# Folding the score bias into the query weights, and unread TensorE matmuls in the gaps of an audio-tower kernel

**Profiler page.** How to read it: one execution, slowest core, us unless ns; L and a number is a source line. 1 busy time by engine, 2 the same in 40 slices (tenths; PEclk the granted TensorE clock), 3 DMA queues, 4 the chain that set the end, 5 groups by cost and what they waited for, 6 DMA issues and landing times.

```text
span 9559.3 us, 144038 instructions
## 1 busy us (share of the span) xinstructions
PE 7853.4 (82%) x31102; PEld 5639.0 (59%) x31102; DVE 7186.2 (75%) x38086; ACT 5584.4 (58%) x10056; POOL 7068.6 (74%) x7318
## 2 busy tenths in 40 slices
PE   8788787888878789887888878898887888778752
PEld 6556565666656566565666656566565666456530
DVE  3677777878787777878778787777878778777665
ACT  3546555666656566565666656666565666556532
POOL 0777777777777777777777777777777777777777
PEclk7888888999989899898999989899898999889875
DMA  0334445455555545555455554545555455554543
GB/s 28 106 106 131 131 135 155 149 142 148 151 153 151 143 148 152 148 153 148 149 149 146 154 147 148 153 144 149 146 148 157 146 147 148 145 145 135 140 129 101
DMA packets 983194, 1339.44 MB, mean 140 GB/s; under 512 B 599121, under 2 KB 730578, under 8 KB 967570
## 3 DMA queue, kind: packets, MB, share of 16 engines
q0 software_dynamic: 350208, 956.77, 34.7%
q1 hardware_dynamic: 632082, 373.03, 13.6%
HBM read 1203.41 MB, written 126.62 MB: 139 GB/s over the span
## 4 chain that ended last, share of the span: by engine, by line
PE 31%; POOL 25%; DVE 15%; issue 12%; ACT 5%; DMA 1%; DVEq 0%; POOLq 0%; ACTq 0%
POOL ring L487 25%; PE bank_a L559 5%; PE bank_c L559 4%; DVE ring L1379 3%; PE bank_u L680 3%; PE bank_d L701 3%; PE bank_s L646 2%; PE bank_d L719 2%; PE bank_c L591 2%; PE bank_b L571 1%; PE bank_d L709 1%; PE bank_a L600 1%; PE bank_b L600 1%; DVE half_u L1215 1%; DVE half L1210 1%
## 5 line engine op out<-in xcount | busy, mean ns | idle before, releaser
L487 POOL DMA_INDIRECT ring<-in_experts,expert x7296 | 7066.1, 968 | 2477.2 <-issue 2398.8
L1379 DVE CUSTOM_DVE_ANT_0 ring<-ring,tok 128x128 f32<-128x128 f32 x7296 | 1614.0, 285 | 449.2 <-DMA ring<-in_experts,expert 431.6
L680 PE MATMUL bank_u<-ring,ident 128*128 128x512 f32 x1824 | 1085.6, 685 | 186.9 <-ACT ring L948 136.8
L948 ACT ACTIVATE ring<-ring,val 128x128 f32<-128x128 f32 x3648 | 1147.7, 390 | 57.6 <-DVE val L1393 51.5
L1402 DVE SCALAR_TENSOR_TENSOR acc<-ring,val,acc 128x128 f32<-128x128 f32 x3192 | 902.8, 345 | 14.5 <-DVE val L1393 2.4
L701 PE MATMUL bank_d<-dense_q,down 128*128 128x256 f32 x1792 | 607.9, 471 | 363.9 <-DVE dense_acc L1336 278.7
L939 ACT ACTIVATE gelu<-dot 128x16 f32<-128x16 f32 x456 | 98.4, 216 | 1311.9 <-DVE dot L1379 1311.0
L559 PE MATMUL bank_a<-h,dw 128*128 128x256 f32 x3584 | 859.2, 392 | 4.8 <-issue 4.8
L559 PE MATMUL bank_c<-h,dw 128*128 128x256 f32 x3584 | 815.9, 378 | 0.0
L709 PE MATMUL bank_d<-gate,up 128*128 128x256 f32 x1792 | 549.4, 435 | 266.9 <-DVE gate L1324 266.8
L559 PEld LDWEIGHTS bank_a<-h,dw 128*128 128x128 f32 x3584 | 670.2, 193 | 153.4 <-issue 65.8
(11 more groups left out here) (199 smaller groups left out, 15300.0 us busy)
## 6 DMA issues: line engine op xcount, KB each, us to landing
ring<-in_experts,expert POOLq DMA_INDIRECT x7296
masks_d<-staged SPq DMA_DIRECT2D x112, 1024.0 KB
mask<-masks_d SPq DMA_DIRECT2D x224, 512.0 KB
down<-in_down_t SPq DMA_DIRECT2D x448, 128.0 KB
up<-in_up_b SPq DMA_DIRECT2D x448, 128.0 KB
out<-outt SPq DMA_DIRECT2D x114, 64.0 KB
xin<-in_x SPq DMA_DIRECT2D x32, 200.0 KB
w<-in_w SPq DMA_DIRECT2D x2, 1536.0 KB
```

Of the source, the lines that this page charges most:

```text
L487: pool.indirect_dma_start(ring[:, slot % RING, k, :], None, t["experts"], bass.IndirectOffsetOnAxis(ap=expert[:, g % 2, col:col + 1], axis=0),
L680: mm(bank_u[:, :].rearrange("p (k d) -> p k d", d=DIM), ident[:, :], ring[:, slot % RING, ON_DVE:TOPK, DIM:2 * DIM], start=(head == 0), st ...
L948: last = activate(up_row, up_row, ACT.Copy, scale=val[:, pair % 2, col:col + 1])
L1379: last = v.tensor_tensor_reduce(ring[:, r, k, 0:DIM], ring[:, r, k, 0:DIM], tok[:, g % 2, 0:DIM], 1.0, 0.0, ALU.mult, ALU.add, d[:, col:co ...
```

**Timings so far.**

- time, median of 3 runs: 9582.17 us (9568.53 to 9589.08)
- the profiled execution: 9561.05 us, span 9559.3 us
- TensorE busy, mean granted clock: 7853.4 us (82%), 0.878
- VectorE busy: 7186.2 us (75%)
- ScalarE busy: 5584.4 us (58%)
- GpSimd busy: 7068.6 us (74%)

**Task.**

```python
h = tok(x)                      # embedding, 8 conv/MLP layers, LN: 32 sequences of 512 x 128
h = h + attention(layernorm(h)) # linear attention, 8 heads, elu(q)+1, elu(k)+1
# product-key mixture: layernorm(h) is q_tok
qh = (q_tok @ Wq.T + bq).reshape(-1, H, 2, HALF)               # H=8, HALF=64
sub_scores = jnp.einsum('nhcf,hcef->nhce', qh, keys)           # 128 scores for each of 16 lists
s, idx = jax.lax.top_k(sub_scores, 8)
...                             # 8 of the 64 pairs for each head -> indices, best_s
x = jax.nn.gelu(jnp.einsum('nd,nhkd->nhk', q_tok, w_down[indices]))
out = jnp.einsum('nhk,nhkd->nd', x * softmax(best_s), w_up[indices])
h = h + out
```

**Change tried.**

- Before the score weights are made, VectorE adds to every row of `ffn_wq` one constant, (bias - sum of the row) / 128, so that the row's sum is the bias. The scores are then taken from `qs` = `qc` + 1, written by ScalarE once for each sequence; `next_s` is the copy for the dense tiles. The bias matmul, `score_b` and the split in three parts are gone. The score weights are made in the prologue's stages 4 to 7, not 1 to 4.
- TensorE runs `keep_busy` matmuls (128 x 384 float32, results never read): 6 before `kv` and 2 before `attn_out` in an attention stage; in a cycle without a front 3, 1 and 1, and 2 more after a cycle with a second dense piece. In the first cycle without a front TensorE also waits until the last norm is written.

```diff
@@ keep_busy
+            def keep_busy(spare, times):
+                for _ in range(times):
+                    mm(spare[:, 0:INTER], ident[:, :], w1[:, 0, :], start=True, stop=True)
@@ make_score_w
-                if c:
-                    pe.wait_ge(score_w_copied, c)
+                if c == 0:
+                    pe.wait_ge(bias_folded, 1)
+                if c >= 2:
+                    pe.wait_ge(score_w_copied, c - 1)
                 for i in range(4):
                     hc = 4 * c + i
-                    mm(bank_s[0][:, i * NKEY:(i + 1) * NKEY], fwq_s[:, hc, :], keys_s[:, hc, :],
-                       start=True, stop=True)
-                    last = mm(bank_s[1][0:3, i * NKEY:(i + 1) * NKEY], fbq_s[:, hc:hc + 1].broadcast_to([HALF, 3]),
-                              keys_s[:, hc, :], start=True, stop=True)
+                    last = mm(bank_s[c % 2][:, i * NKEY:(i + 1) * NKEY], fwq_s[:, hc, :], keys_s[:, hc, :],
+                              start=True, stop=True)
@@ scores
                 mm(bank_s[place % 2][:, :], src[:, of * P:(of + 1) * P], score_w[:, c * CHUNK:(c + 1) * CHUNK],
-                   start=True, stop=False)
-                mm(bank_s[place % 2][:, :], ones_b[:, :], score_b[:, c * CHUNK:(c + 1) * CHUNK],
-                   start=False, stop=True).then_inc(scored, 1)
+                   start=True, stop=True).then_inc(scored, 1)
@@ TensorE, cycle
                 begun = c > 0 or plan.burst
+                idle = st is None and not (plan.last and c < AHEAD)
...
+                if idle and plan.front.get(c - 1, (0, 0))[1] == STAGES - 1:
+                    pe.wait_ge(normed, at(17, (q * QUAD + plan.front[c - 1][0]) * 2 * LNS + 2 * LNS))
+                if idle and c - 1 in plan.second:
+                    keep_busy(bank_a, 2)
                 second_done(q, plan, c - 1)
...
                 if st == ATTN_AT:
+                    keep_busy(bank_b, 6)
                     kv(m)
+                if idle:
+                    keep_busy(bank_a, 3)
                 dense_begun(q, plan, c)
...
                     spread_den(m)
+                    keep_busy(bank_b, 2)
                     attn_out(m)
+                if idle:
+                    keep_busy(bank_a, 1)
                 dense_done(q, plan, c)
                 if st in MLP_AT:
                     project(m, MLP_AT[st])
+                if idle:
+                    keep_busy(bank_a, 1)
                 second_begun(q, plan, c)
@@ ScalarE
+            def shift_query(m):
+                act_e.wait_ge(normed, at(17, m * 2 * LNS + 2 * LNS))
+                activate(qs[:, :], qc[:, :], ACT.Identity, bias=ones[:, 0:1]).then_inc(shifted_q, 1)
@@ VectorE
-            def split_bias(r):
...
+            def fold_bias():
+                dve.wait_ge(loaded, 16 * len(LOADS))
+                after(step(v.tensor_reduce(fold_sum[:, :], fwq_s, AX.X, ALU.add)))
+                after(step(v.tensor_tensor(fold_add[:, :], fbq_s, fold_sum[:, :], ALU.subtract)))
+                after(step(v.tensor_scalar(fold_add[:, :], fold_add[:, :], 1.0 / DIM, None, ALU.mult)))
+                v.tensor_tensor(fwq_s, fwq_s, fold_add[:, :].unsqueeze(2).broadcast_to([HALF, 2 * PH, DIM]), ALU.add)\
+                    .then_inc(bias_folded, 1)
```

More of the change, by code:

```diff
@@ L55 @@
 TURN_AT = 1
+FOLD_AT = 3
 assert GSLOTS % RING == 0 and LISTS % 2 == 0
@@ L190, in build @@
         score_w = sb("score_w", [P, 2 * PH * NKEY])
-        score_b = sb("score_b", [3, 2 * PH * NKEY], BF16)
-        ones_b = sb("ones_b", [3, P], BF16)
+        fold_sum = sb("fold_sum", [HALF, 2 * PH])
+        fold_add = sb("fold_add", [HALF, 2 * PH])
         kv_b = sb("kv_b", [P, 2 * DIM])
@@ L214, in build @@
         qc = sb("qc", [P, SEQ])
+        qs = sb("qs", [P, SEQ])
         q_exp, q_num, q_elu = hb, xhat, hin
@@ L254, in build @@
         next_q = sb("next_q", [P, GROUP])
+        next_s = sb("next_s", [P, GROUP])
         next_h = sb("next_h", [P, GROUP])
@@ L286, in build @@
         fbq_s = stage[0:HALF, 4928:4928 + 2 * PH]
-        bias_s = stage[0:3, 5120:7168]
-        part_s = stage[0:3, 7168:8192].bitcast(BF16)
         row_b = stage[0:1, 8192:8192 + 2 * DIM]
@@ L302, in build @@
             "emb_made", "emb_copied", "ln_b_made", "ln_b_read", "kv_b_copied"))
-        conv_ready, w1_ready, score_w_made, score_w_copied, score_b_ready = map(sem, (
-            "conv_ready", "w1_ready", "score_w_made", "score_w_copied", "score_b_ready"))
+        conv_ready, w1_ready, score_w_made, score_w_copied, bias_folded = map(sem, (
+            "conv_ready", "w1_ready", "score_w_made", "score_w_copied", "bias_folded"))
         x_loaded = sem("x_loaded")
@@ L334, in build @@
             "end_ready", "end_turned", "end_copied", "end_stored"))
+        shifted_q = sem("shifted_q")
         passed, end_placed = sem("passed"), sem("end_placed")
@@ L655, in next_scores @@
                     if ch == 0 and i == 0:
-                        pe.wait_ge(normed, at(17, (q * QUAD + b) * 2 * LNS + 2 * LNS))
+                        pe.wait_ge(shifted_q, at(68, q * QUAD + (b + 1)))
                     if ch == TURN_AT + 1:
                         pe.wait_ge(tok_ready, at(24, q * GTILES + (g + 2)))
-                    scores(q, i, qc, ch, place + CHUNKS)
+                    scores(q, i, qs, ch, place + CHUNKS)
                 if c in plan.extra:
@@ L663, in next_scores @@
                         pe.wait_ge(dense_copied, at(25, q * 2 + (d + 1)))
-                    scores(q, d, next_q, ch, place + CHUNKS)
+                    scores(q, d, next_s, ch, place + CHUNKS)
             def turn(q, i, place):
@@ L830, in _ @@
                 centre(0, k)
-                if 1 <= k <= CHUNKS:
-                    make_score_w(k - 1)
+                if FOLD_AT < k <= FOLD_AT + CHUNKS:
+                    make_score_w(k - FOLD_AT - 1)
                 variance(0, k)
@@ L847, in _ @@
             pe.wait_ge(score_w_copied, CHUNKS)
[L848 to L851, removed]
+            pe.wait_ge(shifted_q, 1)
+            scores(0, 0, qs, 0, 0)
+            scores(0, 0, qs, 1, 1)
             turn(0, 0, 2)
             pe.wait_ge(tok_ready, 2)
-            scores(0, 0, qc, 2, 2)
-            scores(0, 0, qc, 3, 3)
+            scores(0, 0, qs, 2, 2)
+            scores(0, 0, qs, 3, 3)
             next_scores(0, head_plan, 0)
@@ L877, in copy_score_w @@
                 act_e.wait_ge(score_w_made, c + 1)
-                activate(score_w[:, c * CHUNK:(c + 1) * CHUNK], bank_s[0][:, :], ACT.Copy)
-                activate(bias_s[:, c * CHUNK:(c + 1) * CHUNK], bank_s[1][0:3, :], ACT.Copy)\
+                activate(score_w[:, c * CHUNK:(c + 1) * CHUNK], bank_s[c % 2][:, :], ACT.Copy)\
                     .then_inc(score_w_copied, 1)
@@ L1029, in cycle @@
                     affine_of(m, k)
+                if k == LN_PEER:
+                    shift_query(m)
                 if st in MLP_AT:
@@ L1049, in _ @@
                     affine_of(0, k)
+                if k == LN_PEER:
+                    shift_query(0)
                 if k == 0:
@@ L1054, in _ @@
                     gelus(0, k - 1)
-                if 1 <= k <= CHUNKS:
-                    copy_score_w(k - 1)
+                if FOLD_AT < k <= FOLD_AT + CHUNKS:
+                    copy_score_w(k - FOLD_AT - 1)
                 if k == LN_ATTN:
@@ L1351, in keep_dense @@
                 step(v.tensor_copy(next_h[:, d * P:(d + 1) * P], h2[:, cols]))
-                dve.wait_ge(normed, at(17, (q * QUAD + plan.dense[d]) * 2 * LNS + 2 * LNS))
-                v.tensor_copy(next_q[:, d * P:(d + 1) * P], qc[:, cols]).then_inc(dense_copied, 1)
+                dve.wait_ge(shifted_q, at(68, q * QUAD + (plan.dense[d] + 1)))
+                step(v.tensor_copy(next_q[:, d * P:(d + 1) * P], qc[:, cols]))
+                v.tensor_copy(next_s[:, d * P:(d + 1) * P], qs[:, cols]).then_inc(dense_copied, 1)
             def change_group(q, plan):
@@ L1530, in cycles @@
                     change_group(q, plan)
-            step(v.memset(ones_b[:, :], 1.0))
             after(step(v.tensor_scalar(bq_one[:, :], vecs[:, 4:5], 1.0, None, ALU.add)))
@@ L1544, in _ @@
                     scale_w1(k)
+                if k == FOLD_AT:
+                    fold_bias()
                 if 1 <= k <= LAYERS:
                     add_mlp(0, k - 1)
[L1547 to L1552, removed]
                 if k == LN_ATTN:
```

**Estimate beforehand.** GpSimd's chain of gathers was taken to bound the kernel; 9582 us less 20 to 25, from waits and prologue less a few microseconds for late attention, gave 9560 us, range 9520 to 9600.

**Effect.** The kernel now needs 0.52% less time.

| | before | after |
|---|---|---|
| time, median | 9582.96 us (4 runs, 9568.53 to 9589.08) | 9528.19 us (4 runs, 9523.07 to 9532.29) |
| ratio | | 0.9948, 95% interval 0.9936 to 0.9959 |
| the profiled execution | 9561.05 us | 9532.29 us |
| TensorE busy, mean granted clock | 7853.4 us, 0.878 | 7921.6 us, 0.911 |
| VectorE, ScalarE, GpSimd busy | 7186.2, 5584.4, 7068.6 us | 7192.1, 5596.1, 7081.0 us |

The kernel is 55 us (0.5%) faster; 9560 was predicted. The profiled execution of before was shorter than all its other runs and that of after was the longest of its four, so the pair of profiles shows 29 us of the 55.

The account below looks back on a forecast made before the run.

Parts of the forecast that it names:

- The bound: Whole kernel: GpSimd's chain of 7296 gathers at 1.25 us, not TensorE, sets the time, 9120 of 9320 us.
- The waits: GpSimd at L680, largest right behind an attention stage: about 33 us real, 15 to 25 given back.
- The failed step: Layer cycles: TensorE gets shorter, but GpSimd doesn't wait for it there, so nothing is gained.
- both causes: Cycles behind an attention stage: a bias matmul of 0.4 to 0.6 us per score removed, and the clock lifted.
- a late attention paid out of the ring's slack: Unread matmuls make attention about 3 us late in 31 stages, mostly within the ring's slack; costs a few microseconds.
- The prologue: Before the gathers: bias matmuls and those making the bias go, ScalarE's query shift comes; 2 to 5 us less.
- The rival: Cycles without VectorE slack: low-clock unread matmuls delay dense pieces and L680, 2 us in 24 cycles; 9620 us; slower 0.14.

Follow-up runs that it names:

- the fold alone: The changed kernel without any unread matmul and without the extra wait, only the bias folded into the score weights: 9512.59 us, ratio 0.9934.

**Why the prediction was right in the sign and the range, and short by more than half in size.**

**The bound was right.** That GpSimd's chain of gathers sets the time held in every kernel. Of the idle between gathers, all versions without waits show 2222.4 to 2224.0 us and the kernel before 2255.4; the time can only change in three places: ahead of the first gather, in the real waits for TensorE's row sums, and in how long a gather takes.

**The waits were sized right, and what goes of them wrong.** The forecast gave back 15 to 25 of 33 us of waits and kept the rest, since VectorE is nearly full where they stand. All 33 went. VectorE was nearly full there indeed, as a window of before in the cycles without a front shows (span, then PE, PEld, DVE, ACT, POOL busy, PEclk, DMA share, GB/s):

```profile
4441.00:4462.00 21.00, 11.23 (x23) 5.91 (x23) 19.53 (x111) 10.23 (x21) 14.59 (x16) 0.80 0.53 152
```

The failed step is the sentence that TensorE gets shorter in the layer cycles but that GpSimd doesn't wait for it there, so nothing is gained. The waits behind the attention were the end of a debt made there. Its measure is the consumers' lag behind the gathers: from the start of a cycle's last gather to the gelu of its dot products, 4.6 us at the least. Of the 56 cycles of a turn of the loop, 25 to 32 hold the layers of one front, 34 its attention, 36 to 39 no front, and the waits stood in 37 and 38. Before, the lag was 24.6 us in cycle 33, ahead of the attention, and 34.1 us in cycle 35, behind it. With the bias matmul of the scores left out and nothing else changed, the lag in these cycles was 14.0 and 24.6 us, no gather waited any more, and the kernel took 9536.87 us against 9580.99. The matmul costs about 0.4 us of TensorE's time per score at the high clock (1.27 us from one matmul of the score to the next instruction before, 0.86 after). TensorE's timeline before, at the end of cycle 32:

```profile
4372.16 1.02 PE L646 MATMUL bank_s<-score_w,qc 128*128 128x512 f32 x2
4373.11 0.39 PE L648 MATMUL bank_s<-score_b,ones_b 3*128 3x512 bf16 x1
4373.43 0.70 PE L563 MATMUL bank_a<-h,center 128*128 128x256 f32 x2
```

and two windows of before in the layer cycles:

```profile
4231.00:4252.00 21.00, 21.00 (x100) 16.42 (x99) 15.45 (x81) 13.56 (x25) 15.82 (x18) 1.00 0.52 167
...
4273.00:4294.00 21.00, 17.71 (x78) 13.39 (x78) 18.58 (x106) 13.29 (x24) 15.97 (x17) 0.98 0.66 196
```

Of the six windows of 21 us from 4210 to 4336 us TensorE is busy throughout in five, and for 17.71 us in the sixth. So most of the 0.4 us per score is handed on; in cycles 28 to 33 with five tile scores and three for the dense tiles that makes 3.3 us by this price, and the lag grew by 13.1 us there before and by 7.9 without it. The rest of that difference isn't accounted for.

**The main cause of the measured outcome is the bias matmul that went, not the clock.** With the fold alone and no unread matmul the kernel took 9512.59 us, ratio 0.9934, at a mean granted clock of 0.867, lower than before. That is at least what the whole change brought (0.9948 and, again, 0.9946; the intervals overlap). The forecast named both causes without telling them apart.

**The clock works, but its gain was taken twice and cost something.** The unread matmuls alone, on the kernel before, brought 9540.4 us (0.9964): with them the lag is 17.7 us in cycle 33 instead of 24.6 and grows by 6.8 us through the attention instead of 9.5, which also empties the waits. Beside the fold there was nothing left to remove. On top of it those in cycles without a front changed nothing (9515.81 us), and the eight of an attention stage made the kernel slower, 9531.94 us with the fold and them alone against 9512.59 us with the fold alone.

The forecast had a cost for these eight, a late attention paid out of the ring's slack, "a few microseconds". Six of them stand ahead of `kv`, which in the changed kernel looks so:

```profile
4375.12 4.03 PE L510 MATMUL bank_b<-w,ident 128*128 128x384 f32 x12
```

They took 4.0 us, for which 4.6 were forecast, and `kv` is indeed late: it starts 11.5 us behind the attention's first matmul with them and 8.7 us without (the same two kernels, mean of 31 stages). But the rest of the stage is shorter by more at the high clock, and the last matmul of the attention ends after 21.9 us instead of 24.4. So the attention as a whole is not late. The cost of 16 to 19 us is real, but its path is another: no gather waits, and with the attention's unread matmuls the gathers themselves take 20 us longer (7078.5 us with the fold and them, against 7058.2 us with the fold and only those in the cycles without a front), at the same median of 949 ns. Nearly all gathers over 1.2 us overlap VectorE's two `tensor_scalar` on float32 in SBUF (125 of 130 over the whole trace of the first of these two kernels, 82 of 87 in the second), and the gathers that overlap them hold 16 of the 20 us. By the Trainium skill ("SBUF — State Buffer", section "SBUF: two separate sides") VectorE, in an instruction in a 2-port mode, locks the port pair that GpSimd writes descriptors over; the trace agrees in so far as the long gathers lie on this instruction, and doesn't show its mode. That the unread matmuls move VectorE's work into a worse place against the gathers is what the two traces suggest. It isn't so of them everywhere: on the kernel before, they went with fewer such long gathers, 126 against 151. A kernel with another form of that instruction wasn't run, so this last step isn't shown.

**The prologue was undersized.** The forecast was 2 to 5 us; the first gather starts 9.3 us earlier in the change and 10.3 us earlier with the fold alone. The start varies between profiles of one prologue (225.2 and 230.0 us with the old, 214.9 to 219.2 us in five with the fold), but the two ranges are 6 us apart at the least. The forecast named the matmuls that make the bias, but had a duration only for a bias matmul of the first scores; with those left out and the others kept, the first gather started at 223.7 us. TensorE's timeline of one prologue layer, before:

```profile
55.56 0.49 PE L537 MATMUL bank_s<-ring 64*128 64x128 f32 x2
55.97 0.38 PE L539 MATMUL bank_s<-ring 64*3 64x128 f32 x2
...
58.14 0.38 PE L539 MATMUL bank_s<-ring 64*3 64x128 f32 x2
58.45 0.49 PE L571 MATMUL bank_b<-mean_w,square 128*128 128x1 f32 x3
```

and after:

```profile
102.03 1.16 PE L546 MATMUL bank_s<-ring 64*128 64x128 f32 x8
103.11 1.05 PE L578 MATMUL bank_b<-mean_w,square 128*128 128x1 f32 x8
```

The score work takes 2.89 us of a layer before (55.56 to 58.45) and 1.08 us after (102.03 to 103.11); four such layers make 7.2 us of the 9.3, an estimate from this one.

**The rival didn't come.** Dense pieces and row sums held up behind unread matmuls, 2 us in each of 24 cycles, would have shown as waits for the row sums; the longest left is 0.3 us. Its price doesn't add up either: 48 us make 9608 on top of the 9560, and 9630 on top of the 9582, where 9620 was forecast.

**What stays open.** The measured 55 us are 12 more than the 9.3 and 33 us that the profiles name. The gathers' own time varies between executions of one kernel by 10 us (7078.4 and 7067.9 us for the change), the interval reaches from 39 to 61 us, and the profile of before is of an execution 22 us under its median, so that its gathers can have been shorter than usual. The remaining 12 can't be put down to a cause.

**What to carry to other kernels.**

A wait is paid where the slack ends, not where it is made: follow how far the consumer is behind the producer from cycle to cycle before saying that work in a stretch without waits is free. Two changes that each remove the same wait are worth one of them, so run each alone; here the fold alone was at least as fast as the whole change. Filler work for the clock has to be priced by what it does to the bounding engine as well, even where that engine never waits for it.

**What the runs showed of the hardware that was not expected.**

An indirect gather of 128 rows keeps GpSimd for 0.946 us in the median and 0.30 us of issue, and this pace held for 7296 gathers over 9300 us. One kind of collision stands out: 148 of 1795 gathers of a stretch of the changed kernel overlapped VectorE's float32 `tensor_scalar` in SBUF and took 1.077 us in the mean against 0.961. It makes nearly all gathers over 1.2 us, but not most of those between 1.0 and 1.2 us, whose cause isn't known. And a bias matmul over only 3 partitions is not nearly free: in bf16, with 512 columns, it cost 0.4 us of TensorE's time at the high clock, beside 0.86 us for the float32 one over 128 partitions.
